# A three-layer graph-attention kernel on eight cores: the first weight load moved to ScalarE's queue, the first vectors kept on 8 partitions

### Which function is being tuned?

```python
x = layernorm(x + gat_one_head(x, adj, W, a))          # A: softmax(mask(leaky(e_i + e_j))) @ Wh, then elu
h = elu(gat_layer(x, mask, W1, att_src1, att_dst1, b1, concat=True))      # B: 4 heads of 128
h = gat_layer(h, mask, W2, att_src2, att_dst2, b2, concat=False)          # C: 1 head of 256
x = layernorm(x + h)
# x: (32, 256, 256) f32, adj: (32, 256, 256) int32
# in A: Wh = h @ W;  e_i = Wh @ a[:256];  e_j = Wh @ a[256:]
```

### What does the change do?

`vec` has 8 partitions instead of 128 and is not cleared. Its load is the first instruction of ScalarE's queue and waits for nothing; the load of W0 follows it there and is gone from SyncE's queue, which now begins with x. The matmuls that spread the vectors contract over 8 partitions. The counts of two semaphores follow: `s_pad` has two increments instead of three, and the waits of the split weights are written as `B.split` and `C.split`, with the values of before.

```diff
@@ -71,7 +71,8 @@
 
         PIECE = {"A": 0, "B0": 4}
         PIECES = vectors.shape[0]
-        vec = sb("vec", [P, P])
+        PADS = 2
+        vec = sb("vec", [PIECES, P])
         B.att = sb("attB", [P, 2, HD])
         C.att = sb("attC", [P, 2, D])
         b1x = sb("b1x", [P, B.H, B.F + 2])
@@ -167,6 +168,7 @@
         graphs = [Graph(i) for i in range(NB)]
         CONSTANTS = 4 + 2 * SLOTS
         A.nth, B.nth, C.nth = 1, 2, 3
+        B.split, C.split = 1, 2
 
         A.loads, B.loads, C.loads = 1, B.KT + 1, 3
 
@@ -224,7 +226,6 @@
                 sp.dma_start(out_v[t.at][:, u, :], y2[t.at][:, u, :]).then_inc(s_out, DMA)
 
             t0, t1, t2, t3 = graphs
-            load_weights(A)
             load_xT(t0)
             load_adj(t0)
             load_residual(t0)
@@ -400,8 +401,9 @@
         @block.scalar
         def _(act):
             def load_small():
-                act.wait_ge(s_pad, 1)
-                act.dma_start(vec[0:PIECES, :], vectors).then_inc(s_small, DMA)
+                act.dma_start(vec[:, :], vectors).then_inc(s_small, DMA)
+
+                act.dma_start(A.W[:, :, 0, 2:D + 2], w0.rearrange("(k p) f -> p k f", p=P)).then_inc(A.s_wld, DMA)
 
             def load_table():
                 act.wait_ge(s_cst, CONSTANTS)
@@ -677,7 +679,7 @@
             def finish_b2(b):
 
                 dve.wait_ge(s_cs, 1)
-                dve.wait_ge(s_pad, 3)
+                dve.wait_ge(s_pad, PADS)
                 dve.wait_ge(C.s_wld, C.loads * DMA)
                 nc.vector.tensor_tensor(b2x[:, :], PS[b][:, 0:D + 2], b2x[:, :], ALU.add).then_inc(s_b2x, 1)
 
@@ -824,7 +826,6 @@
                 nc.vector.tensor_scalar(y, y, C.mv[t.at][:, u, 0:1], C.rstd[t.at][:, u:u + 1], ALU.subtract, ALU.mult)\
                     .then_inc(s_rln[u], 1)
 
-            nc.vector.memset(vec[:, :], 0.0).then_inc(s_pad, 1)
             nc.vector.memset(b1x[:, :, 0:2], 0.0).then_inc(s_pad, 1)
             nc.vector.memset(b2x[:, 0:2], 0.0).then_inc(s_pad, 1)
             t0, t1, t2, t3 = graphs
@@ -1006,7 +1007,7 @@
 
             def pick(i):
 
-                return ident[:, i:i + 1].to_broadcast([P, P])
+                return ident[0:PIECES, i:i + 1].to_broadcast([PIECES, P])
 
             def spread_half(n, j, b):
 
@@ -1050,7 +1051,7 @@
             def project(tile, g, b, t):
                 take_bank(b, [B.s_v[tile][g]], t.done)
                 if t.at == 0:
-                    pe.wait_ge(s_split, B.nth - 1)
+                    pe.wait_ge(s_split, B.split)
                 pe.wait_ge(s_loB, t.done)
                 parts = terms(B, range(B.KT))
                 for m, (i, w, k) in enumerate(parts):
@@ -1063,7 +1064,7 @@
                 if first:
                     take_bank(b, [C.s_v[tile][0]], t.done)
                 if t.at == 0:
-                    pe.wait_ge(s_split, C.nth - 1)
+                    pe.wait_ge(s_split, C.split)
                 pe.wait_ge(s_loC[g], t.done)
                 parts = terms(C, (2 * g, 2 * g + 1))
                 for m, (i, w, k) in enumerate(parts):
```

### What did one profiled run look like?

One profiled execution on the slowest core, in us unless ns is written; L12 is line 12 of the kernel. 1 busy time (PEld: TensorE's weight loads), 2 busy tenths in 40 slices (PEclk: granted clock), 3 DMA queues, 4 the chain that ended last, 5 costly groups with the idle time before them and its releaser, 6 DMA issues.

```text
span 97.7 us, 2002 instructions; the slowest of 8 cores (96.8 to 97.7 us)
## 1 busy us (share of the span) xinstructions
PE 86.4 (88%) x540; PEld 74.7 (76%) x540; DVE 69.8 (71%) x301; ACT 75.3 (77%) x206; POOL 57.0 (58%) x98
## 2 busy tenths in 40 slices
PE   5498978998799989999999999999999999998700
PEld 5396846785578879998899899998888899984500
DVE  0032039999799999999987988976359279948761
ACT  3200579899993999999999999999999989377020
POOL 4007522853999475085979999953346783080580
PEclk9999999999999999999999999999999999999999
DMA  1859999999300000000000000000000002003033
GB/s 11 242 133 288 324 285 360 260 331 273 126 7 3 0 0 0 7 3 0 0 0 3 0 0 7 0 0 3 0 0 3 7 0 102 5 0 107 0 104 111
DMA packets 8298, 7.59 MB, mean 78 GB/s; under 512 B 472, under 2 KB 8032, under 8 KB 8288
## 3 DMA queue, kind: packets, MB, share of 16 engines
q1 hardware_dynamic: 8272, 7.47, 26.0%
q10 hardware_dynamic: 16, 0.00, 0.0%
HBM read 6.43 MB, written 1.05 MB: 76 GB/s over the span
## 4 chain that ended last, share of the span: by engine, by line
PE 62%; DVE 8%; DMA 7%; ACT 6%; SPq 5%; issue 4%; POOL 3%; POOLq 1%; DVEq 0%; ACTq 0%
PE PS L1120 14%; PE PS L1057 12%; PE PS L1070 12%; PE PS L1092 7%; PE PS L1110 7%; DMA WB<-L_gnn_W 7%; PE PS L1082 5%; DVE prodB L672 4%; PE PS L1099 3%; SPq L188 2%; PE PS L1129 2%; ACT PS L433 1%; POOL y L321 1%; ACT WhB L417 1%; SPq L210 1%
## 5 line engine op out<-in xcount | busy, mean ns | idle before, releaser
L328 POOL TENSOR_SCALAR probB<-probB,rdenB 128x256 f32<-128x256 f32 x32 | 15.2, 490 | 11.9 <-DVE rdenB L719 11.9
L452 ACT ACTIVATE probB<-probB,aminB 128x256 f32<-128x256 f32 x32 | 17.5, 656 | 0.0
L1120 PE MATMUL PS<-probTB,VB 128*128 128x256 f32 x64 | 16.3, 382 | 0.0
L433 ACT ACTIVATE PS<-PS,VB 128x256 f32<-128x256 f32 x32 | 14.1, 565 | 1.7 <-PE PS L1082 1.7
L288 POOL TENSOR_SCALAR gate_a<-adj_in 128x512 bf16<-128x512 int32 x4 | 7.7, 1934 | 11.2 <-DMA adj_in<-adj 11.2
L692 DVE CUSTOM_DVE_ANT_0 probB<-PS,gate_bc 128x256 f32<-128x256 f32 x32 | 12.1, 418 | 2.2 <-ACT PS L433 1.7
L1120 PEld LDWEIGHTS PS<-probTB,VB 128*128 128x128 f32 x64 | 11.0, 190 | 1.2
L452 ACT ACTIVATION_READ_ACCUMULATOR probB<-probB,aminB 128x1 f32 x32 | 11.1, 347 | 0.0
L1057 PE MATMUL PS<-WhB,inhB 128*128 128x260 f32 x32 | 10.0, 314 | 0.3 <-DVE inlB L747 0.3
L1070 PE MATMUL PS<-WhC,inhC 128*128 128x258 f32 x32 | 9.8, 307 | 0.0
L1092 PE MATMUL PS<-ident,probB 128*128 128x128 f32 x64 | 9.5, 273 | 0.0
(11 more groups left out here) (107 smaller groups left out, 241.7 us busy)
## 6 DMA issues: line engine op xcount, KB each, us to landing
xTin<-x_t SPq DMA_DIRECT2D x4, 256.0 KB, 6.3
adj_in<-adj SPq DMA_DIRECT2D x4, 256.0 KB, 6.1
xres<-x SPq DMA_DIRECT2D x4, 256.0 KB, 6.7
adjT_in<-adj_t SPq DMA_DIRECT2D x4, 256.0 KB, 7.5
out<-y SPq DMA_DIRECT2D x3, 256.0 KB, 2.2
WB<-L_gnn_W SPq DMA_DIRECT2D x2, 256.0 KB, 7.4
WC<-L_gnn_W SPq DMA_DIRECT2D x1, 512.0 KB, 8.7
WA<-L_gnn_W SPq DMA_DIRECT2D x1, 256.0 KB, 3.9
```

The lines of the kernel that those rows point to most:

```text
L328: last = pool.tensor_scalar(p, p, B.rden[t.at][:, k, h:h + 1], 1.0, ALU.mult, ALU.mult)
L433: return nc.scalar.activation(PS[b][:, o:o + N], PS[b][:, 0:N], ACT.Prelu, bias=L.V[t.slot][:, k, h, 1:2], alpha=SLOPE)
L452: last = nc.scalar.activation(p, p, ACT.Exp, bias=B.amin[t.at][:, k, h:h + 1], scale=-1.0, accum_out=den[t.at][:, k, h:h + 1])
L1120: last = nc.tensor.matmul(PS[b][:, o:o + N], B.V[t.slot][:, k, h, 2:B.F + 2], B.probT[h][t.slot][:, k, :], start=(k == 0), stop=(k == NT - 1))
```

### How long did it take before?

| what | value |
|---|---|
| time, median of 3 runs | 100.52 us (98.97 to 100.64) |
| the profiled execution: its time, its span | 99.47 us, 97.7 us (core 1) |
| spans of the 8 cores | 96.8 to 97.7 us |
| granted TensorE clock of the cores | 0.985 to 0.999 |
| busy: PE, ACT, DVE, POOL | 88%, 77%, 71%, 58% |
| chain that ended last | PE 62%, DVE 8%, DMA 7%, ACT 6%, SyncE's queue 5%, issue 4%, POOL 3% |

### What was expected?

It took the start to wait on W0's score columns and the later chain to be 62% TensorE. Vectors -0.3, later W0 0 to +0.3, x nothing; it kept -0.1 to -0.3 of 100.52: 100.2 us, between 98.8 and 101.4.

### Did it help?

The kernel now needs 4.9% more time.

The changed kernel takes 104.69 us (median of 4 runs, 104.19 to 105.09) against 100.31 us for the kernel before (median of 4): ratio 1.0493, 95% interval 1.043 to 1.0556. That is 4.4 us slower, outside the predicted range of 98.8 to 101.4 us. Some executions of a kernel are in a slower state as a whole; ratios and intervals leave them out and medians count them (here one of W0's part alone at 114.16 us, one of W0 ahead of the vectors at 106.11 us, and two of the kernel before at 101.68 and 100.75 us). The profiled execution took 105.09 us; its slowest core (7) has a span of 102.9 us, the others 100.4 to 102.8.

A forecast was written before the change was run, and what follows sets the result against it.

The forecast's parts named there:

- W0 at 5.25 us, and part of a microsecond more for sharing: At the start, W0 issued behind the vectors lands at 5.25 us, slightly later through sharing with x: 0 to +0.3 us.
- Nothing for the matmuls with 8 partitions, which stream the same columns: In the matmuls that spread the vectors, contracting over 8 partitions changes no time, as the columns streamed are the same.
- The vectors 0.3 us sooner: At the start, the vectors' load, issued at about 0.8 instead of 1.08 us, lands some 0.3 us sooner: -0.3 us.
- Nothing for x, which nobody waits for: In SyncE's queue, x is issued 0.50 us sooner, but nobody waits for it here: no gain.
- The way to the slower side: At the start, W0 needs WB's 7.4 us, products start 2.4 us later: 102.9 us; slower by over 2%: 0.05.

The follow-up runs named there:

- W0's part alone: The kernel before with only W0's load moved behind the vectors in ScalarE's queue; 104.89 us against 99.89 (ratio 1.0473).
- W0 ahead of the vectors: The changed kernel with W0 issued before the vectors in ScalarE's queue; 105.44 us against 99.89 (ratio 1.0502).

### Why was the prediction wrong?

The main cause of the measured loss is that W0, moved into ScalarE's queue, shares the DMA engines with all that SyncE issues before and beside it: it landed 5.5 to 7.8 us after its issue (by core) instead of 2.5 to 3.9, so that the first projection started at 8.6 to 11.0 us instead of 6.6 to 8.2. This move alone, with the vectors as they were, made the kernel 4.7% slower (104.89 against 99.89 us), nearly as much as the 4.9% of the whole change; with W0 put back at the head of SyncE's queue and all else as changed, 1.7% was left (101.91 against 99.89 us). When SyncE issued only x until W0 had landed, W0 took 2.9 to 4.4 us again. The second cause is TensorE's half rate behind the matmuls that contract over 8 partitions, 2.4% by itself.

- **W0 at 5.25 us, and part of a microsecond more for sharing.** This step failed. The estimate took the 3.9 us of a load at the head of the only busy queue and applied it to one issued 0.6 us later, beside a queue in which two loads were issued before it and seven more before it landed. On the slowest core W0 landed at 8.8 us. The sign was in the profile before: the vectors, 4 KB, were already in ScalarE's queue and took 3.9 us from issue (1.08 us) to use (5.00 us) on the slowest core. The Trainium skill says it on the page "DMA: Bandwidth & Descriptors", section "Issuing engines are not separate DMA queues": transfers from all issuing engines run on the same 16 DMA engines and interleave, and a second issuer saves only issue time. The runs agree: the issue time saved for x was 0.50 us, and the load that was moved lost 3.5 us on the slowest core (7.4 instead of 3.9).
- **Nothing for the matmuls with 8 partitions, which stream the same columns.** As to their own duration this was right (12 trace records in 2.92 us, before 2.90 on the slowest core); as to what comes behind them it failed. With only the contraction cut from 128 to 8 partitions, and every load and wait as before, the first projection took 3.6 to 3.8 us instead of 2.0 to 2.5 on every core, and the kernel was 2.4% slower (102.79 against 100.23 us). TensorE's two levels are 1.2 and 2.4 GHz; in the kernel before, durations show the upper one from some point within the spread matmuls, right behind them or within the first projection; after 8-partition matmuls only from the end of the first projection or behind it. What in them leaves the lower level (the few rows, or the zeros that filled the other 120 before) was not isolated.
- **The vectors 0.3 us sooner.** The direction was right, the size too small on the slowest core: the matmuls that spread the vectors started at 3.48 us on all cores, where they had started at 3.4 to 5.0. With W0 back in SyncE's queue the first projection started at 6.7 us on all cores, where it had started at 6.6 to 8.2. The half rate ate it: that kernel was 1.7% slower than the one before (101.91 against 99.89 us).
- **Nothing for x, which nobody waits for.** This held where it acts: in the changed kernel TensorE waited for W0, not for x.
- **The way to the slower side: W0, among seven loads of x and adj, needs 7.4 us and lands at 8.75 us, for 102.9 us.** This is what happened to W0 on the slowest core (7.4 us, at 8.8), among nine loads of SyncE's, six of them of x and adj. That a figure borrowed from another load met it so closely was in part luck, as the cores lay between 5.5 and 7.8 us. Slower by over 2% was given a chance of 0.05, and the price was too low. It counted only the late start, 2.4 us. On the slowest core the start was 2.37 us later, and another 2.95 us came from half rate behind it. Filler matmuls that brought TensorE to full rate before the projections took 1.65 us off the changed kernel (103.04 against 104.69 us), although the projections started later (median of the cores 11.2 us against 9.8).

The two halves do not add up: 4.7% and, as the vectors' half was made, 1.7% alone, but 4.9% together. Where only W0 moved, TensorE came to full rate and lost it while it stood idle on five of the cores (the granted clock read 0.50, which is 1.2 GHz), and on the other three it showed no fall; the first projection was slow on all eight (2.8 to 3.8 us). The 8-partition matmuls could then only lengthen the slow stretch: the second projection took 1.9 to 2.3 us with W0's move alone and over 3.2 us on five cores with both. The vectors' earlier load and W0's issue 0.27 us sooner may have given something back; that was not tried. The page "TensorE: Matmul & The Clock Gate" of the Trainium skill (section "What's actually happening") describes the lower level as the default that activity lifts. The runs agree: the first 10 records of every kernel, at 128 columns, took 2.50 us, or 0.25 us each, and 4 such records take 1.22 us at half rate (0.31 each) and 0.61 at full rate (0.15 each). Its warning that recorded clock events have been unreliable (section "Seeing it yourself") fits as well: the changed kernel's column read 1.00 where equal matmuls took nearly twice as long (0.64 us against 0.38).

Open: why W0's part of the engines is as small as it is, and why cores differ by over 2 us in it. That was not isolated. Nor was the early load of the vectors tried with a contraction over 128 partitions.

### What carries over to other kernels?

A first load on which all else waits belongs at the head of the queue that is filled behind it; in a second queue it competed here with what the first issued, and the vectors did too, small as they are (4 KB). Before a kernel's first matmuls are cut down or rearranged, ask what rate TensorE has afterwards: here its early work was also what brought it to full rate, and the loss showed only in the matmuls behind. And when the start is moved, find the first point from which both traces run alike (here the first matmuls that weigh the projected rows, 82.5 to 83.1 us from the end on the slowest core of each of the eight kernels, those of the experiments among them); all that is to be explained lies ahead of it.

### What did the runs show of the hardware?

- Spreading matmuls over 8 partitions took the same time as over 128 on the slowest core (12 records in 2.90 us each; over the cores 2.89 to 2.90 us and 2.21 to 2.90), but, with every load and wait as before, the 8 records of the projection behind them took 3.59 to 3.78 us on the 8 cores instead of 1.98 to 2.51, and the second projection 3.24 to 3.65 us on seven of them instead of 1.91 to 2.01.
- In a pause of 4.89 us the granted clock fell from 1.00 to 0.50, the first projection behind it took 3.78 us, and full rate was back within the second. On three other cores of that run, after pauses of 1.47 to 4.39 us, the clock read 1.00 throughout and the projection took 3.37 to 3.73 us.
- The granted clock read 1.00 in the first stretch of the traces, where durations show half rate; after a fall it read 0.50.
- A 4 KB load behind a 256 KB one in ScalarE's queue, beside SyncE's loads, held TensorE until 5.17 to 6.58 us, although it was issued at about 1.3 us.
